# A four-layer graph network on one core: hyperedge weights by one-hot products, the nodes' own rows of x gathered earlier

## The chip, the cores and the metric

One core of a Trainium2 chip runs the whole network as one program. The metric is the device time of one execution in microseconds. Engines are called PE (TensorE), DVE (VectorE), ACT (ScalarE), POOL (GpSimd) and SP (SyncE, which here only issues transfers).

## The reference

Four graph layers run one after the other on x (50000 nodes of 128 numbers) with 25000 edges; each is followed by x = layernorm(x + layer(x)). The change touches the first, a hypergraph convolution used twice with a batch norm between:

```python
def _hconv(x, W, b, node_idx, edge_idx, hw):
    x = x @ W.T
    D = jax.ops.segment_sum(hw[edge_idx], node_idx, num_segments=N_NODES)
    Dinv = jnp.where(D > 0, 1.0 / D, 0.0)
    ...
    e = jax.ops.segment_sum(Binv[edge_idx][:, None] * x[node_idx], edge_idx, num_segments=N_EDGES)
    out = jax.ops.segment_sum(Dinv[node_idx][:, None] * e[edge_idx], node_idx, num_segments=N_NODES)
    return out + b
```

node_idx is the edges' source, edge_idx their destination, hw the weight of each of 10000 hyperedges. So one weight per edge is looked up, hw[edge_idx], and summed over each node; only the first 10000 destinations are hyperedges, and a larger index is clamped to the last. The other layers (graph attention, an aggregation with two dense layers, and a filter network over edge_attr) are not touched, but a part of the filter network runs beside this layer.

## The kernel before

The 25000 edges are padded to 196 tiles of 128, and four tiles make a group; so every stream over edges has 49 groups. Edges are sorted by destination in a first phase. The source phase sorts them again, by source, while POOL gathers each edge's row of x into early_x (196 indirect transfers, one for 128 rows). Phases are separated by a barrier over all engines.

In a stream each engine runs its own queue in order. `pipelined(eng, last, steps)` writes the queue of one engine out: in iteration q it makes, for each step (n, step) in the order of the list, that step for group q + n. Buffers have four slots, and `free(q)`, `done(q)`, `two_behind(q)` are the semaphore values that stand for "the slot of group q is free", "group q is done" and so on. What sets the order is thus the list of steps of each engine.

**First edge stream** (edge_stream with E, name e1, tiles e_...). PE turns four tiles of early_x (e_ps_x), DVE makes one running sum over 512 columns that starts anew where the flags e_seg_going say so (the scan e_seg_sums, L2733), PE turns it back (e_ps_b), ACT scales it into e_res, SP stores it to ED and loads the flags of later groups, one row of 512 numbers spread over 128 partitions. Beside this POOL makes 196 indirect transfers of one number per partition, early_hw (the weights of the edges in source order, L1166). When its 49 scans are done DVE sorts one more list (e_words, L157, L158, in turns with PE), casts it into coli, waits for the weights, copies them to e_split, and from them makes the inverse sums that go into colf (L1199 to L1212). PE turns e_split between.

**Second node stream** (node_stream, layer 2, name n2, tiles n_...). POOL's queue holds three kinds of indirect transfers, four of each for a group: n_x (rows of ED for nodes in source order), n_own (the nodes' own rows of x), and the scatter of n_res into X:

```python
if g < r.iters:
    r.gather_group(pool, g, x, T["ED"], EI, x_turned)
    pool.wait_ge(xb_ready, free(g))
    for t in range(g * U, g * U + U):
        gather(pool, own[:, g % SLOTS, t % U, :], A["x"], S.coli[:, NOD, t:t + 1]
               ).then_inc(own_in[g % SLOTS], 16)
```

Gathers run eight groups ahead of scatters. PE turns n_x, DVE scans it (n_seg_sums), PE multiplies by the weight, DVE adds n_xb (n_own plus a bias, L1417) to give n_z and takes its statistics, ACT normalizes into n_res. Beside it, twice in an iteration, stands a step of the filter network (n_flt_...): PE L1016, L1023, L1030 and L1033, DVE n_flt_res, n_flt_cut, n_flt_hid (L1110, L1103, L1096, L1089), ACT the exponentials and logarithms; SP loads edge_attr and stores F.

gat1sum is a later phase whose POOL queue, for 49 groups, gathers four tiles and then stores the group before (FD) in one transfer.

## Time and profile before

| what | value |
|---|---|
| median of 3 executions | 5555.3 us (5552.68 to 5570.92) |
| profiled execution, its own time | 5567.96 us |
| its span | 5566.0 us |
| mean granted clock of TensorE | 0.692 of full |
| busy: PE, DVE, ACT, POOL | 55%, 60%, 43%, 66% of the span |

How to read it: a busy share is a mean over about twenty phases with different limits, so it says little by itself. The page and the trace come from one execution, of which times within the program are read. In groups by line, "idle before" is the time in which the engine stood just before these instructions, and behind it who ended the wait; "issue" is time in which it waited for nothing that the profile shows. The share of DMA is the mean busy share of the core's 16 DMA engines. The granted clock is given as a share of 2.4 GHz; 0.5 is the lower level of 1.2 GHz.

### The profile page before, as it was taken

What the parts mean: (1) busy time and instruction counts of PE and PEld (TensorE: products, weight loads), DVE (VectorE), ACT (ScalarE), POOL (GpSimd) and SP (SyncE); (2) the same over time, 40 slices, a digit from 0 to 9 for tenths busy, and PEclk for the clock granted to TensorE, in tenths of its full rate; (3) what the DMA queues carried; (4) which work ended last, traced back from release to release, by engine and by line L of the source; (5) the groups of instructions that cost most, each with busy time, mean ns of one, the idle gap of its engine ahead of it and who ended that gap; (6) DMA issues with size and microseconds to landing.
All of it is one profiled execution on the core that took longest, in us unless ns stands there. A gap on an engine that the chain in (4) does not pass through costs nothing. (4 is left out here: it accounts for less than half of the span.)

```text
span 5566.0 us, 73624 instructions
## 1 busy us (share of the span) xinstructions
PE 3073.7 (55%) x13902; PEld 2320.2 (42%) x13902; DVE 3323.1 (60%) x8911; ACT 2414.4 (43%) x8203; POOL 3699.8 (66%) x3601
## 2 busy tenths in 40 slices
PE   1114148532766667998344279764623446665665
PEld 0003048522544445776233268563422234442332
DVE  7764545464544446997366577685757745564443
ACT  0003025565433335775466423342844546564443
POOL 0577756476777777730777568477754777777777
PEclk9656556555555557999677689887765577777776
DMA  0216069786433335878676579665757843335332
GB/s 14 64 52 187 23 125 227 183 245 189 106 98 99 99 91 139 222 221 198 175 202 199 151 229 297 191 173 132 228 156 237 272 118 116 106 102 144 116 109 81
DMA packets 1239889, 850.80 MB, mean 153 GB/s; under 512 B 147629, under 2 KB 1136829, under 8 KB 1239343
## 3 DMA queue, kind: packets, MB, share of 16 engines
q1 hardware_dynamic: 940974, 542.92, 34.9%
q0 software_dynamic: 117456, 202.87, 14.5%
q10 hardware_dynamic: 181296, 103.45, 6.1%
q14 instruction: 134, 1.09, 0.1%
q8 instruction: 29, 0.48, 0.0%
HBM read 477.15 MB, written 390.02 MB: 156 GB/s over the span
## 5 line engine op out<-in xcount | busy, mean ns | idle before, releaser
L124 POOL DMA_INDIRECT att_got<-X1A,coli x392 | 419.2, 1069 | 317.5 <-DMA att_spare<-in_ident 198.4
L124 POOL DMA_INDIRECT n_x<-ED,coli x392 | 381.9, 974 | 179.5 <-issue 113.4
L2015 PE MATMUL att_d_ps_z<-Wzg,att_d_x_t 128*128 128x256 f32 x784 | 292.3, 538 | 334.1 <-ACT att_d_x_t L2025 240.4
L2015 PEld LDWEIGHTS att_d_ps_z<-Wzg,att_d_x_t 128*128 128x128 f32 x784 | 202.2, 270 | 397.5 <-DVE att_d_z L2058 194.2
L124 POOL DMA_INDIRECT early_x<-in_x,coli x196 | 202.9, 1035 | 245.7 <-ACTq L86 183.2
L124 POOL DMA_INDIRECT coli<-in_src_list,coli x196 | 244.5, 1248 | 71.7 <-issue 62.7
L124 POOL DMA_INDIRECT gat1sum_kept<-F,coli x196 | 203.3, 1037 | 124.3 <-POOLq L88 65.0
L124 POOL DMA_INDIRECT e_x<-HS,coli x196 | 204.5, 1043 | 108.7 <-issue 56.7
L1089 DVE TENSOR_SCALAR n_flt_cut<-n_flt_ps,n_flt_be 128x256 f32<-128x256 f32 x98 | 47.4, 484 | 377.8 <-PE n_flt_ps L1023 377.8
L128 POOL DMA_INDIRECT H<-gat1rows_res,coli x196 | 209.0, 1066 | 89.6 <-issue 89.0
L128 POOL DMA_INDIRECT X<-gat_res,coli x196 | 199.7, 1019 | 83.0 <-issue 56.7
L124 POOL DMA_INDIRECT att_got<-H,coli x196 | 207.8, 1060 | 70.2 <-issue 56.4
L124 POOL DMA_INDIRECT gin_x<-X,coli x196 | 208.0, 1061 | 59.7 <-issue 59.4
L1373 PE MATMUL n_ps_x<-identity,n_x 128*128 128x128 f32 x392 | 96.4, 394 | 270.7 <-DMA n_x<-ED,coli 266.3
L128 POOL DMA_INDIRECT X<-gin_res,coli x196 | 204.8, 1045 | 59.7 <-issue 58.8
L128 POOL DMA_INDIRECT out<-sch_res,coli x196 | 201.6, 1028 | 59.7 <-issue 59.4
L124 POOL DMA_INDIRECT sch_x<-X,coli x196 | 198.7, 1014 | 59.8 <-issue 59.1
L128 POOL DMA_INDIRECT X<-n_res,coli x196 | 193.4, 987 | 67.0 <-issue 58.5
L124 POOL DMA_INDIRECT early_hw<-in_hw,coli x196 | 185.9, 948 | 73.2 <-issue 62.6
L2318 DVE COPY att_terms<-att_got 128x32 f32 (+3 forms) x147 | 24.7, 202 | 348.5 <-DMA att_got<-X1A,coli 233.9
L124 POOL DMA_INDIRECT n_own<-in_x,coli x196 | 185.1, 945 | 59.7 <-issue 58.2
L1857 PE MATMUL dense_ps_o<-W2x,dense_elu 128*128 128x132 f32 x1568 | 202.4, 283 | 1.5 <-DVE dense_res L1925 1.5
(507 smaller groups left out, 11385.3 us busy)
## 6 DMA issues: line engine op xcount, KB each, us to landing
X1A<-dense_rows SPq DMA_DIRECT2D x98, 272.0 KB
H<-dense_res SPq DMA_DIRECT2D x98, 264.0 KB
RAW<-gat1sum_sums ACTq DMA_DIRECT2D x49, 520.0 KB
gat1rows_rows<-RAW SPq DMA_DIRECT2D x49, 520.0 KB
e_seg_going<-going SPq DMA_DIRECT2D x98, 256.0 KB
ED<-e_res SPq DMA_DIRECT2D x98, 256.0 KB
n_seg_going<-goingN SPq DMA_DIRECT2D x98, 256.0 KB
dense_rows<-X SPq DMA_DIRECT2D x98, 256.0 KB
```

Source lines behind the costliest of these rows:

```text
L124: return pool.indirect_dma_start(out, None, table, bass.IndirectOffsetOnAxis(ap=index, axis=0))
L128: return pool.indirect_dma_start(table, bass.IndirectOffsetOnAxis(ap=index, axis=0), values, None, bounds_check=rows - 1, oob_is_err=False)
L1089: dve.tensor_scalar(self.cut1[:, s], self.ps_1[s % 2][:, 0:n], self.be1[:, 0:1], CAP, ALU.add, ALU.min).then_inc(self.cut1_ready, 1)
L1373: t = pe.transpose(ps_x[:, u * P:(u + 1) * P], x[:, s, u, :], S.ident[:])
L1857: t = pe.matmul(ps_o[:, u, 0:H2W], elu[:, s, c, u * P:(u + 1) * P], S.W2x[:, c, :], start=(c == 0), stop=(c == 1))
L2015: t = pe.matmul(self.ps_z[s % 2][:, u, :], self.x_t[:, s, u * P:(u + 1) * P], self.S.Wzg[:], start=True, stop=True)
L2318: t = dve.tensor_copy(terms[:, k, :, bass.ds((i * SLOTS + s) * U, U)], got[:, s, k, :, C:C + 2 * H].rearrange("p u k -> p k u"))
```

## The change

Three things are changed. (1) The source phase no longer makes column indices HYP for the weights. It splits each hyperedge number into its low 7 bits and the rest, as two rows of numbers, and stores them to a new table, hyper. (2) In the first edge stream the weights are no longer gathered. They stand in SBUF as e_table, 128 x 79. For each group SP loads the two rows of digits, each spread over 128 partitions; DVE compares the low digit with the partition's number (one_hot, e_hot, 128x512); PE multiplies e_table by it (look_up, e_ps_h, 79x512); DVE keeps of the 79 rows the one that the high digit names (take, e_taken); PE sums it over the partitions into one row of a 98x256 matrix (count, e_ps_m). (3) POOL's queue there now gathers the nodes' own rows of x, e_own, and stores each group to a new table XO. The second node stream loads n_own from XO with one dense transfer of SP for a group.

POOL's queue at the first edge stream; before, with the end of the source phase ahead of it:

```order
L594 UNCONDITIONAL_BRANCH
L124 DMA early_x<-in_x,coli 128x128 x196
L86 UNCONDITIONAL_BRANCH
L87 ISA
L1162 UNCONDITIONAL_BRANCH
L124 DMA early_hw<-in_hw,coli 128x1 x196
L86 UNCONDITIONAL_BRANCH
L87 ISA x2
```

and now:

```order
L1191 UNCONDITIONAL_BRANCH
L124 DMA e_own<-in_x,coli 128x128 x8
L1204 DMA XO<-e_own 128x4x128
L124 DMA e_own<-in_x,coli 128x128 x4
L1204 DMA XO<-e_own 128x4x128
L124 DMA e_own<-in_x,coli 128x128 x4
```

The one run of 196 narrow gathers has become 49 groups of four wide gathers (e_own), each followed, one group later, by a store to XO.

POOL's queue in the second node stream, before, where the first scatter stands:

```order
L124 DMA n_x<-ED,coli 128x128 x4
L124 DMA n_own<-in_x,coli 128x128 x4
L124 DMA n_x<-ED,coli 128x128 x4
L124 DMA n_own<-in_x,coli 128x128 x4
L128 DMA X<-n_res,coli 50176x128 x4
L124 DMA n_x<-ED,coli 128x128 x4
L124 DMA n_own<-in_x,coli 128x128 x4
```

and now, from its beginning:

```order
L119 DMA n_spare<-in_ident 1x16x1 x4
L124 DMA n_x<-ED,coli 128x128 x32
L128 DMA X<-n_res,coli 50176x128 x4
L124 DMA n_x<-ED,coli 128x128 x4
L128 DMA X<-n_res,coli 50176x128 x4
L124 DMA n_x<-ED,coli 128x128 x4
```

n_own is gone from it; 32 gathers of n_x stand ahead of the first scatter, and then four gathers and four scatters alternate. n_own now stands in SP's queue, one transfer a group, ahead of the flags.

PE's queue in the first edge stream, before (e_ps_x turns, e_ps_b turns back):

```order
L1225 MATMUL e_ps_x<-identity,early_x 128x128 x8
L1234 MATMUL e_ps_b<-identity,e_seg_sums 128x128 x4
L1225 MATMUL e_ps_x<-identity,early_x 128x128 x4
L1234 MATMUL e_ps_b<-identity,e_seg_sums 128x128 x4
L1225 MATMUL e_ps_x<-identity,early_x 128x128 x4
```

and now, with e_ps_h the look-up and e_ps_m the count:

```order
L1288 MATMUL e_ps_b<-identity,e_seg_sums 128x128 x4
L1279 MATMUL e_ps_x<-identity,early_x 128x128 x4
L1305 MATMUL e_ps_m<-e_taken,e_pick 98x256 x2
L1299 MATMUL e_ps_h<-e_hot,e_table 79x512
L1288 MATMUL e_ps_b<-identity,e_seg_sums 128x128 x4
L1279 MATMUL e_ps_x<-identity,early_x 128x128 x4
L1305 MATMUL e_ps_m<-e_taken,e_pick 98x256 x2
L1299 MATMUL e_ps_h<-e_hot,e_table 79x512
```

Each group has a count and a look-up more; they stand behind the two sets of transposes.

The diff, cut to its core:

```diff
         "sort_signs_t": np.ascontiguousarray(signs_t),
         "ident": np.eye(P, dtype=np.float32),
+        "number": r[:, None].astype(np.float32),
...
-        cols = [S.coli[:, a, :] for a in (EI, HYP, NOD, SCN)]
+        cols = [S.coli[:, a, :] for a in (EI, NOD, SCN)]
...
             columns_of(dve, step, turned, psT, cols, 3)
+            step(dve.tensor_scalar(digits[:, 0, :], hyper[:], P - 1, None, ALU.bitwise_and),
+                 dve.tensor_scalar(digits[:, 1, :], hyper[:], 7, None, ALU.logical_shift_right))
+            step(dve.tensor_copy(digits_f[:], digits[:]))
+            marks["digits"] = step.n
...
-            sp.wait_ge(lined, 16)
+            sp.wait_ge(stage, marks["digits"])
+            sp.dma_start(T["hyper"].rearrange("k (p f) -> p k f", p=P), digits_f[:]).then_inc(lined, 16)
+            sp.wait_ge(lined, 32)
...
+            digits = f.sb("digits", [P, SLOTS, 2, U * P])
+            hot = f.sb("hot", [P, 2, U * P])
+            taken = f.sb("taken", [HYPER_COLS, 2, U * P])
+            table, number = f.sb("table", [P, HYPER_COLS]), f.sb("number", [P, 1])
+            pick = f.sb("pick", [HYPER_COLS, 2 * HALF_T - 1])
+            own = f.sb("own", [P, SLOTS, U, C])
+            ps_h = f.ps("ps_h", [P, U * P])
...
+                sp.dma_start(table[:], A["hw"]).then_inc(given, 16)
+                sp.dma_start(number[:], A["number"]).then_inc(given, 16)
+                for m in (hot_ready, looked, taken_ready, counted):
+                    sp.sem_inc(m, SLOTS)
...
-            pipelined(sp, r.iters, [(0, store), (8, load_flags), *(norm.sync_steps(sp) if norm else [])])
+            def load_digits(i, s):
+                q = i * SLOTS + s
+                sp.wait_ge(taken_ready, free(q))
+                for k in range(2):
+                    sp.dma_start(digits[:, s, k, :], T["hyper"][k:k + 1, bass.ds(q * (U * P), U * P)]
+                                 .to_broadcast([P, U * P])).then_inc(digits_in[s], 16)
+
+            pipelined(sp, r.iters, [(0, store), (8, load_flags), *([(9, load_digits)] if E else []), *(norm.sync_steps(sp) if norm else [])])
...
-                for t in range(EDGE_TILES):
-                    gather(pool, E.hw[:, t:t + 1], A["hw"], S.coli[:, HYP, t:t + 1]).then_inc(picked, 16)
-                pool.wait_ge(picked, 16 * EDGE_TILES)
+                for q in range(EDGE_GROUPS + 1):
+                    if q < EDGE_GROUPS:
+                        s = q % SLOTS
+                        if q >= SLOTS:
+                            pool.wait_ge(put[s], (q // SLOTS) * 16)
+                        for t in range(q * U, q * U + U):
+                            gather(pool, own[:, s, t % U, :], A["x"], S.coli[:, NOD, t:t + 1]).then_inc(got[s], 16)
+                    if q >= 1:
+                        s = (q - 1) % SLOTS
+                        pool.wait_ge(got[s], ((q - 1) // SLOTS + 1) * (16 * U))
+                        pool.dma_start(groups_of(T["XO"])[q - 1], own[:, s]).then_inc(put[s], 16)
+                for s in range(SLOTS):
+                    pool.wait_ge(put[s], 16 * stores_of(EDGE_GROUPS, s))
...
 
-            pipelined(dve, r.iters, [(3, add_up), *(norm.vector_steps(dve) if norm else [])])
+            def one_hot(i, s):
+                q = i * SLOTS + s
+                dve.wait_ge(digits_in[s], (i + 1) * 32)
+                dve.wait_ge(looked, two_behind(q))
+                dve.tensor_scalar(hot[:, s % 2], digits[:, s, 0, :], number[:], None, ALU.is_equal).then_inc(hot_ready, 1)
+
+            def take(i, s):
+                q = i * SLOTS + s
+                dve.wait_ge(looked, done(q))
+                dve.wait_ge(counted, two_behind(q))
+                dve.scalar_tensor_tensor(taken[:, s % 2], digits[0:HYPER_COLS, s, 1, :], number[0:HYPER_COLS, :],
+                                         ps_h[0:HYPER_COLS, :], ALU.is_equal, ALU.mult).then_inc(taken_ready, 1)
+
+            if E:
+                dve.memset(pick[:], 0.0).then_inc(cleared, 1)
+                dve.wait_ge(cleared, 1)
+                dve.memset(pick[:, HALF_T - 1:HALF_T], 1.0).then_inc(cleared, 1)
+                dve.wait_ge(given, 32)
+            pipelined(dve, r.iters, [(3, add_up), *([(6, one_hot), (5, take)] if E else []), *(norm.vector_steps(dve) if norm else [])])
...
             dve.wait_ge(stage, step.n)
-            dve.wait_ge(picked, 16 * EDGE_TILES)
-            step(dve.tensor_copy(split[:], E.hw[:].rearrange("e (p h) -> e h p", h=2)))
-            marks["split"] = step.n
-            dve.wait_ge(turned, 2)
+            dve.wait_ge(counted, r.iters + SLOTS)
             step(dve.tensor_copy(line[:], ps_m[0:HALF_T, 1, 0:2 * P]))
             step(dve.tensor_tensor_scan(run[:], E.going[0:HALF_T, :], line[:], 0.0, ALU.mult, ALU.add))
             marks["run"] = step.n
-            dve.wait_ge(turned, 3)
+            dve.wait_ge(turned, 2)
             step(dve.tensor_copy(over[:], ps_m[0:HALF_T, 0, 0:1]))
...
             if not E:
                 pipelined(pe, r.iters, [(2, back), (4, turn)])
                 return
-            for q in range(-4, r.iters):
-                if 0 <= q + 2 < r.iters:
-                    back((q + 2) // SLOTS, (q + 2) % SLOTS)
-                if q + 4 < r.iters:
-                    turn((q + 4) // SLOTS, (q + 4) % SLOTS)
+
+            def look_up(i, s):
+                q = i * SLOTS + s
+                pe.wait_ge(hot_ready, done(q))
+                pe.wait_ge(taken_ready, behind(q))
+                pe.matmul(ps_h[0:HYPER_COLS, :], table[:], hot[:, s % 2], start=True, stop=True).then_inc(looked, 1)
+
+            def count(i, s):
+                q = i * SLOTS + s
+                pe.wait_ge(taken_ready, done(q))
+                for h in (2 * q, 2 * q + 1):
+                    t = pe.matmul(ps_m[0:HALF_T, 1, 0:2 * P], pick[:, HALF_T - 1 - h:2 * HALF_T - 1 - h],
+                                  taken[:, s % 2, h % 2 * 2 * P:(h % 2 + 1) * 2 * P], start=(h == 0),
+                                  stop=(h == HALF_T - 1), skip_group_check=True)
+                t.then_inc(counted, 1)
+
+            pe.wait_ge(given, 32)
+            pe.wait_ge(cleared, 2)
+            for q in range(-6, r.iters):
+                for n, part in ((2, back), (4, turn), (4, count), (6, look_up)):
+                    if 0 <= q + n < r.iters:
+                        part((q + n) // SLOTS, (q + n) % SLOTS)
             pe.wait_ge(loaded, 32)
             sorter.tensor(pe, stage, S.ident[:])
             turn_columns(pe, stage, marks["places"], turned, ps_m, places, 1, 1, S.ident[:])
-            pe.wait_ge(stage, marks["split"])
-            for h in range(2):
-                t = pe.transpose(ps_m[0:HALF_T, 1, h * P:(h + 1) * P], split[:, h, :], S.ident[:])
-            t.then_inc(turned, 1)
             pe.wait_ge(stage, marks["run"])
             pe.matmul(ps_m[0:HALF_T, 0, 0:1], E.match[0:HALF_T, 0:HALF_T], run[:, SORT_F - 1:SORT_F],
...
@@ -1335,7 +1402,12 @@
             def store(i, s):
                 r.store(sp, i, s, (res, groups_of(T["HS"])))
 
-            run(sp, [*([(0, store)] if first else []), (8, load_flags)], beside.sync_steps(sp))
+            def load_own(i, s):
+                q = i * SLOTS + s
+                sp.wait_ge(xb_ready, free(q))
+                sp.dma_start(own[:, s], groups_of(T["XO"])[q]).then_inc(own_in[s], 16)
+
+            run(sp, [(0, store) if first else (8, load_own), (8, load_flags)], beside.sync_steps(sp))
...
@@ -1352,10 +1424,6 @@
                 g = q + ahead
                 if g < r.iters:
                     r.gather_group(pool, g, x, T["ED"], EI, x_turned)
-                    pool.wait_ge(xb_ready, free(g))
-                    for t in range(g * U, g * U + U):
-                        gather(pool, own[:, g % SLOTS, t % U, :], A["x"], S.coli[:, NOD, t:t + 1]
-                               ).then_inc(own_in[g % SLOTS], 16)
...
             def add_bias(i, s):
                 q = i * SLOTS + s
-                dve.wait_ge(own_in[s], (i + 1) * (16 * U))
+                dve.wait_ge(own_in[s], (i + 1) * 16)
...
+           "ED": (EP + P, C), "XO": (EP, C), "hyper": (2, SORT_N), "HS": (EP, C), "X1": (NP_, C), "X1A": (NP_, C + 2 * HEADS), "H2": (NP_, H2W),
```

## Rows read from the trace of the kernel before

**Rows 1.** Timeline, edge stream's end: start, length, engine, line, operation [idle before <-releaser].

```profile
564.44 0.27 DVE L1188 COPY e_words<-early_places 128x256 int32<-128x256 int32 x1
...
652.48 0.36 DVE L305 CAST coli<-e_ps_m 128x196 int32<-128x196 f32 x1 [0.85 <-PE e_ps_m L317]
...
710.22 0.26 DVE L1196 COPY e_split<-early_hw 128x196 f32<-128x196 f32 x1 [57.38 <-DMA early_hw<-in_hw,coli]
...
711.30 0.42 DVE L1199 COPY e_line<-e_ps_m 98x256 f32<-98x256 f32 x1 [0.82 <-PE e_ps_m L1250]
...
717.86 0.36 DVE L1212 COPY colf<-e_ps_m 128x196 f32<-128x196 f32 x1 [0.75 <-PE e_ps_m L1257]
```

**Rows 2.** By tile: duration ns min/median/max, first and last start, edge stream.

```profile
L124 POOL DMA_INDIRECT early_hw<-in_hw,coli x196: 940/944/1147, 459.6 to 707.1; - x196
...
L2733 DVE TENSOR_TENSOR_SCAN e_seg_sums<-e_seg_going,e_seg_sums,e_ps_x x49: 1278/1280/1281, 467.2 to 563.2; 128x512 f32<-128x512 f32 x49
```

**Rows 3.** Windows: length, busy us (count) by engine, granted clock, DMA share, GB/s.

```profile
467.00:565.00 98.00, 65.56 (x380) 54.75 (x380) 63.15 (x51) 53.34 (x189) 74.14 (x79) 0.79 0.82 246
...
1376.00:1475.00 99.00, 69.02 (x238) 49.88 (x238) 51.80 (x165) 39.05 (x108) 75.00 (x79) 0.60 0.42 106
1475.00:2075.00 600.00, 387.04 (x1248) 276.61 (x1248) 275.38 (x901) 225.31 (x624) 457.30 (x469) 0.53 0.39 98
3231.00:3540.00 309.00, 302.62 (x1555) 265.35 (x1556) 218.15 (x243) 102.69 (x143) 242.64 (x245) 0.98 0.98 289
```

**Rows 4.** Groups by line, 1475 to 2075: busy us, mean ns | idle before.

```profile
L128 POOL DMA_INDIRECT X<-n_res,coli x160 | 157.8, 986 | 48.8 <-issue 48.5 <-ACT n_res L937 0.3
L124 POOL DMA_INDIRECT n_x<-ED,coli x153 | 152.5, 996 | 46.6 <-issue 46.6
...
L1373 PE MATMUL n_ps_x<-identity,n_x 128*128 128x128 f32 x156 | 41.5, 418 | 187.1 <-DMA n_x<-ED,coli 187.1
```

**Rows 5.** Windows of n_seg_sums alone; the scan is its VectorE operation.

```profile
1387.00:1474.00 87.00, 12.41 (x57) 12.07 (x56) 9.38 (x8) 0.59 0.42 107
1474.00:2073.00 599.00, 74.03 (x312) 71.08 (x312) 49.22 (x40) 0.53 0.39 98
```

**Rows 6.** Timeline, second node stream, its last full iteration.

```profile
2066.97 0.48 DVE L1089 TENSOR_SCALAR n_flt_cut<-n_flt_ps,n_flt_be 128x256 f32<-128x256 f32 x1 [6.55 <-PE n_flt_ps L1023]
...
2070.06 1.06 PE L1023 MATMUL n_flt_ps<-n_flt_e_t,n_flt_w 128*128 128x256 f32 x2
...
2071.25 0.48 DVE L1089 TENSOR_SCALAR n_flt_cut<-n_flt_ps,n_flt_be 128x256 f32<-128x256 f32 x1 [2.75 <-PE n_flt_ps L1023]
...
2072.82 1.26 DVE L2733 TENSOR_TENSOR_SCAN n_seg_sums<-n_seg_going,n_seg_sums,n_ps_x 128x512 f32<-128x512 f32 x1
...
2074.77 0.67 DVE L1417 SCALAR_TENSOR_TENSOR n_xb<-n_own,n_bias 128x512 f32<-128x512 f32 x1
...
2079.41 0.48 DVE L1089 TENSOR_SCALAR n_flt_cut<-n_flt_ps,n_flt_be 128x256 f32<-128x256 f32 x1 [2.65 <-PE n_flt_ps L1023]
```

**Rows 7.** POOL's groups in the later phase gat1sum, then FD by tile.

```profile
L124 POOL DMA_INDIRECT gat1sum_kept<-F,coli x196 | 203.3, 1037 | 124.3 <-POOLq L88 65.0 <-issue 59.3
...
L2603 POOL DMA_DIRECT2D FD<-gat1sum_kept x49: 787/804/817, 3243.4 to 3536.0; - x49
```

**Rows 8.** DMA queues and issues: first 467 to 565, then 3231 to 3540.

```profile
q1 hardware_dynamic: 30462, 24.00, 80.0%
...
ED<-e_res SPq DMA_DIRECT2D x46, 256.0 KB
e_seg_going<-going SPq DMA_DIRECT2D x45, 256.0 KB
...
q1 hardware_dynamic: 58800, 38.54, 48.9%
q0 software_dynamic: 10192, 25.71, 25.9%
...
gat1sum_rows<-XS SPq DMA_DIRECT2D x49, 256.0 KB
```

More of the change, by code:

```diff
@@ L394 @@
 KD, SF, RF, BINV, DINV = range(5)
-SRC, SCD, PERM, DST, SCL, EI, HYP, NOD, SCN, HI, SRC2 = range(11)
+SRC, SCD, PERM, DST, SCL, EI, NOD, SCN, HI, SRC2 = range(10)
+HYPER_COLS = -(-N_HYPER // P)
 class Tables:
@@ L408, in __init__ @@
         self.own_terms = sb("own_terms", [P, EDGE_TILES, 2])
-        self.coli = sb("coli", [P, 11, EDGE_TILES], I32)
+        self.coli = sb("coli", [P, 10, EDGE_TILES], I32)
         self.joins = sb("joins", [HALF_T, 2, EDGE_TILES])
@@ L442, in __init__ @@
         self.x = sb("early_x", [P, EDGE_TILES, C])
-        self.hw = sb("early_hw", [P, EDGE_TILES])
         self.going = sb("early_going", [P, SORT_F])
@@ L581, in source_phase @@
         key, off, prv, nxt, new = (f.sb(n, [P, SORT_F]) for n in ("key", "off", "prv", "nxt", "new"))
-        arr = f.sb("arr", [P, 4, SORT_F])
+        arr = f.sb("arr", [P, 3, SORT_F])
+        hyper, digits = f.sb("hyper", [P, SORT_F], I32), f.sb("digits", [P, 2, SORT_F], I32)
+        digits_f = f.sb("digits_f", [P, 2, SORT_F])
         lastpos = f.sb("lastpos", [P, SORT_F], I32)
@@ L621, in _ @@
                  dve.tensor_copy(arr[:, 0, :], bits[:, 0, 1, :]),
-                 dve.tensor_scalar(arr[:, 1, :], bits[:, 1, 1, :], float(N_HYPER - 1), None, ALU.min),
-                 dve.tensor_copy(arr[:, 2, :], key[:]),
-                 dve.scalar_tensor_tensor(arr[:, 3, :], key[:], -SKIP, E.last[:], ALU.add, ALU.mult))
-            step(dve.tensor_scalar(arr[:, 3, :], arr[:, 3, :], SKIP, None, ALU.add))
+                 dve.tensor_scalar(hyper[:], bits[:, 1, 1, :], float(N_HYPER - 1), None, ALU.min),
+                 dve.tensor_copy(arr[:, 1, :], key[:]),
+                 dve.scalar_tensor_tensor(arr[:, 2, :], key[:], -SKIP, E.last[:], ALU.add, ALU.mult))
+            step(dve.tensor_scalar(arr[:, 2, :], arr[:, 2, :], SKIP, None, ALU.add))
             marks["arr"] = step.n
             columns_of(dve, step, turned, psT, cols, 3)
+            step(dve.tensor_scalar(digits[:, 0, :], hyper[:], P - 1, None, ALU.bitwise_and),
+                 dve.tensor_scalar(digits[:, 1, :], hyper[:], 7, None, ALU.logical_shift_right))
+            step(dve.tensor_copy(digits_f[:], digits[:]))
+            marks["digits"] = step.n
         @block.tensor
@@ L1128, in edge_stream @@
             places = f.sb("places", [P, 1, SORT_F])
-            split = f.sb("split", [P, 2, HALF_T])
-            line, run = f.sb("line", [HALF_T, SORT_F]), f.sb("run", [HALF_T, SORT_F])
-            some, safe = f.sb("some", [HALF_T, SORT_F]), f.sb("safe", [HALF_T, SORT_F])
+            digits = f.sb("digits", [P, SLOTS, 2, U * P])
[5 more added lines that the diff above has]
+            ps_h = f.ps("ps_h", [P, U * P])
+            given, hot_ready, looked, taken_ready, counted, cleared = (f.sem(n) for n in (
+                "given", "hot_ready", "looked", "taken_ready", "counted", "cleared"))
+            digits_in, got, put = f.sems("digits_in"), f.sems("got"), f.sems("put")
+            line, run, some, safe = (seg.going[0:HALF_T, s, h * SORT_F:(h + 1) * SORT_F]
+                                     for s in range(2) for h in range(2))
             over = f.sb("over", [HALF_T, 1])
             ps_m = f.ps("ps_m", [P, 2, 512])
-            loaded, stage, turned, picked = (f.sem(n) for n in ("loaded", "stage", "turned", "picked"))
+            loaded, stage, turned = (f.sem(n) for n in ("loaded", "stage", "turned"))
         else:
@@ L1210, in _ @@
             marks["inverse"] = step.n
-            dve.wait_ge(turned, 4)
+            dve.wait_ge(turned, 3)
             dve.tensor_copy(S.colf[:, DINV, :].rearrange("e (p h) -> e h p", h=2),
@@ L3347, in lay_out @@
         src_list=src_p.reshape(-1, 1),
-        hw=np.ascontiguousarray(a["L0_gnn_hyperedge_weight"].reshape(-1, 1)),
+        hw=turned(padded(a["L0_gnn_hyperedge_weight"], HYPER_COLS * P).reshape(HYPER_COLS, P)),
         L0_W1T=turned(a["L0_gnn_W1"]), L0_W2T=turned(a["L0_gnn_W2"]),
```

1 line of the change is left out of this document (removed).

## Prediction

> **What bounds the kernel now.** I read the engine shares of the page first: no engine is busy over two thirds of the span, so the phases have to be read one by one. The change touches two, the first edge stream (names beginning with e_, until 718 us) and the second node stream (names beginning with n_, its groups from before 1376 to after 2079 us).
>
> In the first edge stream the timeline of its end shows two chains. VectorE makes its 49 scans from 467.2 us on and begins the sort at 564.44 us, and its last cast of the sort ends at 652.84 us, 88.4 us later. Then it stands 57.4 us, until the last of the 196 four-byte gathers of the weights has landed, which POOL made from 459.6 to 707.1 us. From e_line (711.30 us) to the end of the copy into colf (718.22 us) are another 6.9 us [rows 1, 2]. So here the queue of POOL sets the end, not the loop, which is over 150 us before it. The loop itself runs on transfers: in its 98 us the DMA engines are 0.82 busy at 246 GB/s [rows 3].
>
> In the second node stream POOL is the bound. Between 1475 and 2075 us it makes 469 transfers in 600 us [rows 3], three kinds in equal parts (n_x, n_own, the scatter of n_res); two of the kinds are 996 and 986 ns busy with 0.30 us of issue ahead of each, and POOL waits 0.3 us for another engine with them. TensorE waits 187.1 us for gathered n_x [rows 4]. Twelve such transfers make a group. The scans give the pace: 39 intervals in 599 us, 15.4 us each. Before 1474 us, when POOL made no stores yet but gathers alone and ran eight groups ahead, seven intervals took 87 us, 12.4 us each [rows 5]. The last full iteration, after the last gather, shows the same from inside: from n_flt_cut at 2066.97 to n_flt_cut at 2079.41 are 12.44 us, two filter steps of 4.3 us that pass from VectorE to TensorE and back, and some 4 us of scan, n_xb and the like between them [rows 6]. That is the floor under POOL.
>
> **The change part by part.**
> *Node stream.* POOL loses 196 of 588 transfers. Eight are left in a group: four at 0.996 + 0.30 and four at 0.986 + 0.30 us, 10.3 us, less than 12.4. So the ring of VectorE and TensorE becomes the bound: 39 intervals × (15.4 − 12.4) = 117 us less. The other nine intervals and the tail were already on that floor. I put the gain at 117 us. The dense load of n_own goes to SP's queue, ahead of the flags and of the filter's loads; it waits for n_xb of four groups before, which ends 2.6 us after the start of the scan, 1.4 us after the end that the flags wait for anyway [rows 6]. Behind it stand the edge_attr loads, wanted only in the second filter step, so I cost it at nothing; if that cover were gone it would cost up to 1.4 us an iteration, 69 us. DMA is 0.39 busy there [rows 3], so the 256 KB a group that arrive densely instead of by gather change nothing.
>
> *Edge stream, POOL.* 196 gathers of four bytes become 196 gathers of 512 bytes and 49 stores of 256 KB. The same pattern stands in the later phase gat1sum, 196 gathers and 49 stores; the stores of FD begin from 3243.4 to 3536.0 us, 6.1 us a group, with the DMA engines 0.98 busy [rows 3, 7]. Two groups of gathers come ahead of the first store; begun at 459.6 us, the queue is through at 459.6 + 12 + 48 × 6.1 = 764 us, some 768 with the last landing. That alone is a floor for the phase: 768 against 718, +50 us.
>
> *Edge stream, the look-up.* Each group adds to VectorE one_hot (128x512) and take (79x512). No such row is there; n_xb, 128x512 too, is 0.67 us, and n_flt_cut, 256 columns out of PSUM, doubled would be 0.96 [rows 6]; I take 0.7 and keep 1.0 as the upper end. With the scan at 1.26 us a group is 2.7 to 3.3 us of VectorE. TensorE gets a product of 512 columns and two of 256. Two of 256 take 1.06 us in a stretch whose clock was mostly the lower level [rows 3, 6]. With the two sets of four transposes, 512 columns each like the rest, a group is 4 × 1.06 = 4.2 us there, and at 2.4 GHz half of it. Both are less than what follows.
>
> *Edge stream, transfers.* SP now loads two more rows of 512 numbers spread over 128 partitions, 256 KB each, per group. By the queue table 46 stores and 45 flag loads take 80.0% of 16 engines for 98 us, 1254 engine-us, 13.8 for each 256 KB; in gat1sum, beside POOL's gathers, 3 × 49 transfers of that size (two of rows, one of spread keys) take 48.9% of 16 × 309, or 16.4 each [rows 8]. POOL's four gathers and a store take 25.9% of 16 × 309 / 49 = 26.1 engine-us a group, 4.3 per us at its own pace of 6.1 us [rows 8]. SP's four transfers a group then need 55 to 66 engine-us. Sixteen engines at 0.93, between the 0.82 of this loop and the 0.98 of gat1sum but nearer to gat1sum, where POOL works like this too, give 14.9 per us, of which 10.6 are left for SP: 5.2 to 6.2 us a group; I take 5.6, on the side of this loop's own 13.8. The first six steps only load: three transfers, about 4 us each, 24 us in all. The loop ends at 467 + 24 + 46 × 5.6 = 749 us, where it now ends at 564. Then nothing hides the sort: + 88.4 + 6.9 = 844 us, against 718.2: 126 us more. The wait for the weights (57.4 us, and e_split with its transposes, 1.1 us) is gone, and this is in the sum. The bounds on the step: 4.2 us (TensorE at the lower clock) and 6.2 us (16.4 a transfer, all in lockstep with POOL); the loop then ends between 467 + 20 + 46 × 4.2 = 680 and 776 us, and the phase costs +57 to +153 us.
>
> The Trainium skill, DMA: Bandwidth & Descriptors, Specifications, gives a fabric ceiling of 435 GB/s and about 358 GB/s of HBM for a core. By the second figure the 1.57 MB of a group would be an estimate of 4.4 us, hardly more than TensorE needs, and the phase would cost some 66 us more instead of 126. The highest mean of a stretch here is 289 GB/s at a share of 0.98 [rows 3], so the trace does not bear it out for pieces of this size, and I stay with engine time.
>
> *The rest.* The source phase gets three more vector operations and a store of 256 KB; it ends with POOL's 196 gathers of early_x, behind which VectorE stands, so I cost this at nothing; uncovered it would be three operations of 256 columns at 0.27 to 0.42 us [rows 1] and 13.8 / 16 = 0.9 us of all engines, some 2 us. One column of four less to transpose there is as small.
>
> Sum: −117 + 126 = +9 us. Against the profiled execution's own 5568.0 us (span 5566.0) that is 5577; that execution lies 12.7 us above the median of 5555.3, and from the median I get 5564 us. A measurement of this kernel can tell 0.3%, 17 us, from no change, so the forecast is: no change that can be told. Two large terms cancel; the step at which they do so exactly is 5.4 us.
>
> **The rivals.**
> *Transfers keep up (faster).* The step of the edge stream is 4.2 to 4.8 us, bound by TensorE or near it. For it: gat1sum shows that 0.98 of the engines can be had with POOL at its pace, and at 13.8 a transfer that gives 55 / (15.7 − 4.3) = 4.8 us. Against it: this loop, from SP's four slots, has no more than 0.82 now [rows 3]. It ends at 680 to 708 us, the phase costs +57 to +85 us, and the sum is −60 to −32: 5495 to 5523 us. The two figures of the Trainium skill, DMA: Bandwidth & Descriptors, Specifications, point to this case.
> *The spread rows are slow (slower).* Place: the digit loads of SP in the edge stream. All 128 partitions read one row of 2 KB, three such streams instead of one. For it: transfers with such a stream among them cost 16.4 engine-us beside gathers, against 13.8 without [rows 8]. If a transfer takes 16.4 or more, or the share stays at 0.82, the step is 6.2 us, the loop goes in lockstep with POOL and ends at 776 to 795 us, the phase costs +153 to +172, and the sum is +36 to +55: 5591 to 5610 us. It decides from a step of 5.8 us on, where the sum passes 17 us.
> *The node stream gives more or less.* If TensorE's clock rose to 2.4 GHz for longer (granted 0.53 to 0.60 of full now [rows 3]), the stream would fall to POOL's 10.3 us: another 39 × 2.1 = 82 us or more, 5480 us. Against it: the stretch that already ran without the wait for POOL had 0.60. If instead SP's new wait holds up the filter's loads, 1 us an iteration costs 48 us: 5612 us.
> *The change does not shorten the node stream at all* would need another queue at 15 us there; nothing in the rows shows one.
>
> **How the numbers follow.** Forecast (sum between −17 and +17, step 5.1 to 5.7): 0.38. Transfers keep up: 0.28. Spread rows slow: 0.25. Node stream gives more: 0.05, less: 0.04. So faster by over 0.3% 0.33, within 0.3% 0.38, slower 0.29. The forecast's own range is 5547 to 5581 us; with both large rivals, less the outer part of each, 5505 to 5605 us.
>
> **What would show it.** Right, if the profile after has scans of n_seg_sums 12.4 us apart to the end, POOL idle for some 2 us a group there, and a wait of TensorE for n_x that is gone; in the edge stream scans 5.2 to 6.0 us apart, DMA engines over 0.9 busy, the last scan near 749 us, the first sort operation right behind it, no wait before e_line, and POOL done before VectorE, near 768 us. The look-up step is wrong if VectorE or TensorE, and not a DMA, ends most waits of that loop; the floor of the node stream is wrong if its scans are closer than 12 us or POOL still never waits.

## The result, and the profile after

The changed kernel takes 5483.8 us, the median of 4 runs (5482.1 to 5485.9), against 5556.9 us before (4 runs, 5552.7 to 5570.9). The ratio is 0.9864, with a 95% interval of 0.9846 to 0.9882: 73 us less, clearly faster. Forecast were 5564 us and no change that can be told, with a range from 5505 us; the time lies below it, 80 us under the forecast. Its profiled execution took 5485.9 us, with a span of 5484.2 us, against 5566.0 before.

First the edge stream. The windows of the changed kernel (columns as in [rows 3]: length, busy us of PE, its weight load, DVE, ACT and POOL, granted clock, DMA share, GB/s) for the middle of the loop and for the sort behind it:

```profile
482.00:664.00 182.00, 130.56 (x620) 81.44 (x618) 103.86 (x133) 49.57 (x175) 138.14 (x149) 0.95 1.03 336
671.00:757.00 86.00, 10.28 (x30) 4.33 (x30) 68.55 (x261) 0.76 (x3) 66.98 (x71) 0.51 0.32 96
```

The DMA share is 1.03 at 336 GB/s, where the loop of before had 0.82 and 246 and the later gat1sum 0.98 and 289 [rows 3]. (The share adds up the times of packets; over 1 they must overlap.) TensorE's granted clock is 0.95, so it ran mostly at its upper level of 2.4 GHz. By tile (minimum, median and maximum in ns, first and last start in us), here are the scan, the two new vector operations, and POOL's transfers:

```profile
L2801 DVE TENSOR_TENSOR_SCAN e_seg_sums<-e_seg_going,e_seg_sums,e_ps_x x49: 1265/1270/1280, 476.6 to 668.3; 128x512 f32<-128x512 f32 x49
```

```profile
L1226 DVE TENSOR_SCALAR e_hot<-e_digits,e_number x49: 485/486/720, 468.0 to 663.3; 128x512 f32<-128x512 f32 x49
L1232 DVE SCALAR_TENSOR_TENSOR e_taken<-e_digits,e_number,e_ps_h x49: 725/736/742, 472.5 to 665.7; 79x512 f32<-79x512 f32 x49
```

```profile
L124 POOL DMA_INDIRECT e_own<-in_x,coli x196: 938/945/1167, 459.3 to 752.3; - x196
L1204 POOL DMA_DIRECT2D XO<-e_own x49: 797/804/995, 468.9 to 755.8; - x49
```

49 scans from 476.6 to 668.3 us are 3.99 us a step. I had forecast 5.6, and a last scan near 749. POOL's stores are (755.8 - 468.9) / 48 = 5.98 us apart, as forecast (6.1). The waits of the middle of the loop (us in total, times, longest):

```profile
ACT e_res L1345 <- DMA ED<-e_res: 116.6, 39, 4.7
DVE e_hot L1226 <- DMA e_digits<-hyper: 77.5, 44, 3.5
PEld e_ps_h L1299 <- DVE e_hot L1226: 65.6, 36, 3.4
```

VectorE waits for the digits to land, and ScalarE for a slot of e_res, whose store has not landed. TensorE's waits for e_hot and e_taken follow from VectorE's. Then the end of the phase, to be laid beside [rows 1]; the timeline has start, length, engine, line, operation and the idle time before it:

```profile
669.48 0.27 DVE L1245 COPY e_words<-early_places 128x256 int32<-128x256 int32 x1
```

```profile
755.78 0.80 POOL L1204 DMA_DIRECT2D XO<-e_own  x1 [1.72 <-DMA e_own<-in_x,coli]
...
757.12 0.36 DVE L305 CAST coli<-e_ps_m 128x196 int32<-128x196 f32 x1 [0.85 <-PE e_ps_m L317]
757.57 0.42 DVE L1253 COPY e_seg_going<-e_ps_m 98x256 f32<-98x256 f32 x1
...
764.12 0.36 DVE L1266 COPY colf<-e_ps_m 128x196 f32<-128x196 f32 x1 [0.75 <-PE e_ps_m L1324]
```

The sort starts at 669.48 us, right behind the last scan, and ends at 757.48; the wait of 57.4 us for the weights is gone, and e_line stands as the copy into e_seg_going (L1253). The phase's last vector operation ends at 764.48, against 718.22 before: 46.3 us more, where 126 was forecast. POOL issued its last store at 755.78, so the two queues end almost together.

Now the node stream. The scans' windows, to be laid beside [rows 5], and POOL's groups and main waits, beside [rows 4]:

```profile
1427.00:1520.00 93.00, 14.33 (x66) 14.06 (x67) 11.46 (x9) 0.65 0.60 137
1520.00:2005.00 485.00, 72.41 (x320) 70.33 (x319) 50.59 (x40) 0.58 0.44 118
```

```profile
L128 POOL DMA_INDIRECT X<-n_res,coli x168 | 176.6, 1051 | 139.7 <-ACT n_res L946 93.8 <-issue 46.0
L124 POOL DMA_INDIRECT n_x<-ED,coli x160 | 154.0, 962 | 48.7 <-issue 48.7
```

```profile
DVE n_flt_cut L1098 <- PE n_flt_ps L1032: 220.9, 84, 2.7
...
POOL X L128 <- ACT n_res L946: 93.8, 39, 7.2
```

The last 39 intervals run from the scan at 1521.2 to the one at 2004.0 us: 482.8 us, 12.38 each, against 599.3 before. That is 116.5 us less, where 117 was forecast. POOL now waits for ScalarE's n_res, 93.8 us in 520; before it was 0.3 in 600. The first nine intervals are shorter too, 93.7 us against 107.6. One by one the first five are 5.1, 10.4, 9.3, 8.9 and 10.9 us, where they were 7.7, 13.8, 12.4, 11.4 and 12.5; the other four are 12.3 us on average now and 12.4 before. The windows around the third and fourth interval now, and of the third before:

```profile
1440.00:1450.00 10.00, 6.58 (x30) 4.38 (x29) 6.08 (x19) 3.61 (x9) 7.56 (x9) 0.84 0.91 140
1450.00:1461.00 11.00, 7.93 (x36) 5.36 (x35) 8.14 (x27) 4.11 (x12) 4.39 (x5) 0.81 0.56 129
```

```profile
1387.00:1399.00 12.00, 6.22 (x21) 4.61 (x21) 5.16 (x17) 1.80 (x5) 8.95 (x11) 0.59 0.35 95
```

The rows of ED now arrive sooner (POOL makes 32 gathers ahead of its first scatter, not 64), and TensorE's granted clock was 0.84 and 0.81 there instead of 0.59. So 12.4 us was read at a clock near 0.6, and the two intervals of about 9 us went with more of the upper level. What raised the clock there, and how much of the gain is its doing, no run shows.

In all the scans of this stream span 576.6 us instead of 706.9, 130.3 less.

| stretch of the profiled execution | before, us | after, us | difference |
|---|---|---|---|
| start of the program to the end of the first edge stream | 718.2 | 764.5 | +46.3 |
| on to the start of the second node stream | 633.9 | 648.0 | +14.1 |
| second node stream, to its last scatter | 761 | 632 | -129 |
| all that follows, to POOL's last transfer | 3446 | 3433 | -13 |

The second and fourth rows belong to phases that the change does not touch. In the other eight kernels run below, what follows the last scatter takes between 3426 and 3443 us, with no order in it, so I read nothing into the fourth row. The second is less clear. The stretch between the starts of the two node streams is 606 to 616 us in the five others that hold the look-up (618 after), and 602 to 606 in the three that do not (604 before). So some of the +14 may belong to the change; nothing that was run shows why. Left are +46 and -129, -83 us. The two profiled executions are 82 us apart; the medians are 73 apart, as the profiled execution before was one of the longest of its kernel.

### The profile page after: what moved, and what is told of

Same layout as the page of the kernel before. It is cut to its first block and busy times, and to the rows that moved or that the text cites. A ratio compares the mean times of both kernels' runs of the same rounds, so it can differ in the third digit from the quotient of the medians.

```text
span 5484.2 us, 74653 instructions
## 1 busy us (share of the span) xinstructions
PE 3112.0 (57%) x14192; PEld 2332.8 (43%) x14192; DVE 3377.7 (62%) x9012; ACT 2413.8 (44%) x8203; POOL 3536.8 (64%) x3454
## 5 line engine op out<-in xcount | busy, mean ns | idle before, releaser
L124 POOL DMA_INDIRECT coli<-in_src_list,coli x196 | 230.1, 1174 | 70.1 <-issue 63.7
L124 POOL DMA_INDIRECT e_own<-in_x,coli x196 | 188.9, 964 | 69.9 <-issue 59.4
L1449 PE MATMUL n_ps_o<-n_w,n_seg_sums 128*128 128x128 f32 x784 | 172.3, 392 | 46.6 <-ACT n_res L1520 46.6
```

What stands on the lines that cost most here:

```text
L124: return pool.indirect_dma_start(out, None, table, bass.IndirectOffsetOnAxis(ap=index, axis=0))
L1449: t = pe.matmul(ps_o[s % 2][:, u * C:(u + 1) * C], seg.sums[:, s, u * P:(u + 1) * P], w[:], start=True, stop=True)
```

## The experiments

Two terms make the result, and the one that was mis-sized is the step of the edge stream's loop. What sets 3.99 us? Two theories were tested. An engine-us is one DMA engine busy for one us.

**D**, transfers. A transfer of SP of 256 KB costs some 13.2 engine-us and sixteen engines give some 16.5 per us, of which POOL takes 4. From the queues of the changed kernel, 482 to 664 us (packets, MB, share of the 16 engines; then transfers by table):

```profile
q1 hardware_dynamic: 40998, 45.36, 77.7%
q0 software_dynamic: 6200, 15.66, 25.1%
...
e_digits<-hyper SPq DMA_DIRECT2D x85, 256.0 KB
ED<-e_res SPq DMA_DIRECT2D x44, 256.0 KB
e_seg_going<-going SPq DMA_DIRECT2D x43, 256.0 KB
```

77.7% of 16 x 182 us over 44 stores, 43 flag loads and 85 digit loads is 13.2 each, and 25.1% of 16 is 4.0 per us for POOL.

**R**, the ring. VectorE and TensorE pass one_hot, look_up, take and count to each other, and that takes 4.0 us whatever the transfers do.

**1. The look-up alone.** POOL does nothing in the first edge stream, and the second node stream gathers n_own as before.

```diff
             if E:
-                for q in range(EDGE_GROUPS + 1):
...
+                pass
...
-            run(sp, [(0, store) if first else (8, load_own), (8, load_flags)], beside.sync_steps(sp))
+            run(sp, [*([(0, store)] if first else []), (8, load_flags)], beside.sync_steps(sp))
...
                     r.gather_group(pool, g, x, T["ED"], EI, x_turned)
+                    pool.wait_ge(xb_ready, free(g))
+                    for t in range(g * U, g * U + U):
+                        gather(pool, own[:, g % SLOTS, t % U, :], A["x"], S.coli[:, NOD, t:t + 1]
+                               ).then_inc(own_in[g % SLOTS], 16)
```

> Only the look-up by one-hot products; POOL is idle in the first edge stream, and the second node stream gathers n_own itself as before. Theory D (transfers set the 4.0 us step of that loop: an SP transfer of 256 KB costs 13.2 engine-us there and the 16 engines give 16.5 per us): four transfers need 52.8 / 16.5 = 3.2 us, the last scan is near 630 us, the phase ends near 730 us (764 in the changed kernel, 718 before), the node stream is back at 15.4 us: total about 5556.9 + 12 = 5569 us. Rival R (the ring between VectorE and TensorE sets 4.0 us, whatever the transfers do): last scan near 668 us, phase end near 764, total about 5603 us.

Measured: 5578.9 us, ratio to before 1.003 (1.0017 to 1.0042). The scan by tile, and the loop's middle:

```profile
L2787 DVE TENSOR_TENSOR_SCAN e_seg_sums<-e_seg_going,e_seg_sums,e_ps_x x49: 1269/1270/1281, 475.7 to 637.7; 128x512 f32<-128x512 f32 x49
```

```profile
485.00:635.00 150.00, 121.95 (x609) 76.17 (x608) 101.53 (x130) 49.71 (x175) 0.00 (x0) 0.99 0.99 299
```

```profile
q1 hardware_dynamic: 41239, 44.76, 99.1%
```

The step is (637.7 - 475.7) / 48 = 3.37 us, near D's 3.2 and far from R's 4.0: without POOL's traffic the loop is faster though no operation of VectorE or TensorE is gone. The DMA share is 0.99 with SP alone, so the engines are as good as full. The 169 transfers of that window cost 14.1 engine-us each, not 13.2, which puts the step somewhat over D's number. TensorE's clock rose too, from 0.95 to 0.99, but its busy time for a group fell only from 2.9 to 2.8 us, so the clock cannot make up 0.6 us of the step.

**2. The nodes' own rows alone.** The weights are still gathered, first; then POOL gathers e_own and stores XO.

```diff
                 for t in range(EDGE_TILES):
                     gather(pool, E.hw[:, t:t + 1], A["hw"], S.coli[:, HYP, t:t + 1]).then_inc(picked, 16)
-                pool.wait_ge(picked, 16 * EDGE_TILES)
+                for q in range(EDGE_GROUPS + 1):
...
+                        pool.dma_start(groups_of(T["XO"])[q - 1], own[:, s]).then_inc(put[s], 16)
```

> Only the nodes' own rows moved: POOL gathers the 196 weights as before, then gathers e_own and stores XO, and the second node stream loads n_own densely. POOL needs 248 us for the weights and 49 x 6.0 us for the rows: the phase ends near 1005 us instead of 718, +287; the node stream gives back 130: total about 5557 + 157 = 5714 us. If the rows went faster when no stream of SP runs beside them (5.2 us a group instead of 6.0), the phase would end near 965 us, total 5674.

Measured: 5710.9 us, ratio 1.0277 (1.0256 to 1.0299).

```profile
L1179 POOL DMA_DIRECT2D XO<-e_own x49: 787/804/841, 717.2 to 993.5; - x49
```

The stores run from 717.2 to 993.5 us, 5.76 us apart with nothing of SP beside them; so POOL's pace is almost its own, and SP's streams beside it cost it 4% (5.98). The look-up alone costs 18 us and this half alone costs 150, yet together they give 73: the look-up takes the weights out of POOL's queue, and the own rows take their place instead of standing behind them.

**3. Digits loaded once.** The loads of the digits leave the loop.

```diff
             def load_digits(i, s):
                 q = i * SLOTS + s
-                sp.wait_ge(taken_ready, free(q))
...
+            if E:
+                for s in range(SLOTS):
+                    load_digits(0, s)
-            pipelined(sp, r.iters, [(0, store), (8, load_flags), *([(9, load_digits)] if E else []), *(norm.sync_steps(sp) if norm else [])])
+            pipelined(sp, r.iters, [(0, store), (8, load_flags), *(norm.sync_steps(sp) if norm else [])])
...
-                dve.wait_ge(digits_in[s], (i + 1) * 32)
+                dve.wait_ge(digits_in[s], 32)
```

> The changed kernel, but only the digits of the first four groups are loaded and used for all 49, so the weights summed are not those of the other groups; every operation of the engines is still there. Theory D: two transfers instead of four, 26.4 / (16.5 - 4.3) = 2.2 us, so the loop falls to what TensorE is busy, about 3.0 us a step, last scan near 620 us. Rival R: the step stays at 4.0 us, last scan at 668 us. By D the sort then ends near 715 us and POOL's queue, through at 757 us, holds the phase: it ends near 760 us and the total falls by only 4 us, to 5480; by R the total is 5484. If POOL's transfers were slowed by SP's, its step would fall from 6.0 to 5.2 us too, POOL would end near 720 us, and the total would be near 5445.

Measured: 5465.9 us, ratio 0.9826 (0.9810 to 0.9843).

```profile
L2804 DVE TENSOR_TENSOR_SCAN e_seg_sums<-e_seg_going,e_seg_sums,e_ps_x x49: 1266/1280/1281, 477.6 to 600.8; 128x512 f32<-128x512 f32 x49
```

```profile
485.00:600.00 115.00, 115.00 (x622) 79.94 (x621) 102.98 (x132) 50.72 (x179) 91.22 (x99) 1.00 0.97 289
```

The step is 2.57 us; R is out. TensorE is now busy 115.0 of 115.0 us at a clock of 1.00, and the others wait for it more than for transfers:

```profile
ACT e_res L1348 <- PE e_ps_b L1291: 49.9, 35, 1.5
...
ACT e_res L1348 <- DMA ED<-e_res: 14.2, 9, 2.8
DVE e_seg_sums L2804 <- PE e_ps_x L1282: 11.1, 38, 0.4
```

That is TensorE's floor, which I had put at 3.0 from the busy time of the changed kernel. The DMA engines are nearly full as well (0.97), so the floor of the transfers lies close to it here. The total fell by 18 us, not 4: POOL's last store is at 748.3 us instead of 755.8, and the phase, held by it, ended some 12 us sooner.

**4. Digits as bf16.** They are whole numbers of 127 at most, which bf16 holds exactly, and a group's two rows lie side by side, so that one spread transfer of 256 KB brings both.

```diff
-                for k in range(2):
-                    sp.dma_start(digits[:, s, k, :], T["hyper"][k:k + 1, bass.ds(q * (U * P), U * P)]
-                                 .to_broadcast([P, U * P])).then_inc(digits_in[s], 16)
+                sp.dma_start(digits[:, s].rearrange("p k e -> p (k e)").bitcast(F32),
+                             T["hyper"][:, bass.ds(q * (U * P), U * P)].to_broadcast([P, U * P])).then_inc(digits_in[s], 16)
```

> The changed kernel with the digits as bf16, the two rows of a group side by side, so that SP loads them in one spread transfer of 256 KB instead of two. Theory D: three transfers, 39.6 / (16.5 - 4.3) = 3.2 us a step, last scan near 630 us, sort ended near 717 us. The phase is held by POOL to about 760 us: total 5480 us, 4 less than the changed kernel. Rival R: step 4.0, total 5484. A third way: operations that read bf16 are slower on VectorE, and the step is over 3.6 us.

Measured: 5474.5 us, ratio 0.9835 (0.9818 to 0.9851).

```profile
L2802 DVE TENSOR_TENSOR_SCAN e_seg_sums<-e_seg_going,e_seg_sums,e_ps_x x49: 1265/1270/1281, 473.4 to 620.0; 128x512 f32<-128x512 f32 x49
```

```profile
485.00:615.00 130.00, 113.03 (x580) 71.83 (x579) 97.07 (x125) 46.75 (x164) 102.92 (x111) 1.00 1.03 338
```

The step is 3.05 us at a share of 1.03, again D (3.2). The interval of its ratio overlaps that of the changed kernel, so the gain of 9 us is not proved by itself: VectorE's chain ends 48 us sooner (716.2 us), but POOL's last store is still at 749.0.

**5 and 6. One gather of four put back.** If two queues of nearly the same length hold the phase, shortening one is worth little, and shortening both is worth much. So the fourth tile of each group's n_own is gathered in the second node stream again, where POOL has 2 us a group to spare; once with the bf16 digits and once without.

```diff
+OWN_EARLY = 3
...
-                        for t in range(q * U, q * U + U):
+                        for t in range(q * U, q * U + OWN_EARLY):
                             gather(pool, own[:, s, t % U, :], A["x"], S.coli[:, NOD, t:t + 1]).then_inc(got[s], 16)
...
+                        pool.dma_start(groups_of(T["XO"])[q - 1][:, 0:OWN_EARLY], own[:, s, 0:OWN_EARLY]).then_inc(put[s], 16)
...
                     r.gather_group(pool, g, x, T["ED"], EI, x_turned)
+                    pool.wait_ge(xb_ready, free(g))
+                    for t in range(g * U + OWN_EARLY, g * U + U):
+                        gather(pool, own[:, g % SLOTS, t % U, :], A["x"], S.coli[:, NOD, t:t + 1]
+                               ).then_inc(own_late[g % SLOTS], 16)
```

> The changed kernel with the three-and-one split of the n_own gathers alone, the digits still in two f32 loads. POOL is through near 700 us, but VectorE's chain (last scan 668, sort, 9 us) still ends near 760 us and holds the phase: total as the changed kernel, 5484 us, perhaps 4 us less because POOL moves a quarter less. If the phase were held by POOL alone, it would be 5440 us. If the node stream lost by the fifth gather, 5520 us or more.

Measured: 5480.1 us, ratio 0.9857 (0.9842 to 0.9872), the same as the changed kernel. POOL's last store is at 710.9 us, but the copy into colf ends at 760.6.

> The bf16 digits, and one of the four gathers of n_own in a group put back into the second node stream (three are made in the first edge stream and stored, 192 KB a group). POOL in the edge stream: 3 gathers of 1.26 and a store of 1.1 us, 4.9 us a group, through near 700 us instead of 750. VectorE's chain (616 + 86 + 9) ends near 716 us and now holds the phase, which ends some 35 us before that of digits_bf16. POOL in the node stream: 10.45 + 1.27 = 11.7 us, under 12.4, so the step stays at 12.4 there. Theory D (two queues side by side in the edge stream, the longer one counts; 12.4 us of VectorE and TensorE in the node stream): total 5474.5 - 35 = 5440 us. Rival: POOL also waits there for n_res (2.3 us a group now), so that the fifth gather comes on top, the step is 13.2 to 13.7 and 40 to 60 us are lost again: 5480 to 5500 us.

Measured: 5428.3 us, ratio 0.9768 (0.9755 to 0.9781), the fastest of all; its interval lies clear of the changed kernel's.

```profile
L1206 POOL DMA_DIRECT2D XO<-e_own x49: 772/794/923, 466.0 to 696.7; - x49
```

```profile
714.97 0.36 DVE L1268 COPY colf<-e_ps_m 128x196 f32<-128x196 f32 x1 [0.75 <-PE e_ps_m L1326]
```

```profile
1480.00:1960.00 480.00, 363.66 (x1238) 259.50 (x1236) 273.90 (x894) 224.78 (x623) 331.81 (x333) 0.60 0.44 118
```

```profile
POOL X L128 <- ACT n_res L949: 38.2, 19, 7.3
```

The phase ends with VectorE's chain, at 715.33 us, 3 us before where it ended in the kernel before, although it now holds three quarters of the own rows too. In the node stream POOL still waits 38.2 us for n_res in 480, and the scans are 12.36 us apart (1468.5 to 1950.5 us, 39 intervals): the floor there holds for a POOL that needs 11.7 us a group. So bf16 alone gave 9 us, the split alone 4, and both 56, of which 49 lie in this phase (its end at 715.33 instead of 764.48 us). By their intervals the two small ones cannot be told from nothing; the third can.

**7 and 8. Was the loop of before bound by transfers?** My prediction had let its DMA share of 0.82 count as what such a loop gets from the engines. Two edits of the kernel before test this, one with a third transfer a group and one with a single one.

```diff
+            def load_more(i, s):
+                q = i * SLOTS + s
+                sp.wait_ge(more_in[s], (i + 1) * 16)
+                sp.dma_start(more[:, s], T["going"][:, bass.ds(q * (U * P), U * P)].to_broadcast([P, U * P])).then_inc(more_in[s], 16)
...
-            pipelined(sp, r.iters, [(0, store), (8, load_flags), *(norm.sync_steps(sp) if norm else [])])
+            pipelined(sp, r.iters, [(0, store), (8, load_flags), *([(9, load_more)] if E else []), *(norm.sync_steps(sp) if norm else [])])
```

and, for the single one:

```diff
-            pipelined(sp, r.iters, [(0, store), (8, load_flags), *(norm.sync_steps(sp) if norm else [])])
+            if E:
+                for s in range(SLOTS):
+                    load_flags(0, s)
+            pipelined(sp, r.iters, [(0, store), *([] if E else [(8, load_flags)]), *(norm.sync_steps(sp) if norm else [])])
```

> The kernel before, in whose first edge stream SP loads the flags of each group a second time, into a buffer that nobody reads: three transfers of 256 KB a group instead of two, at 2.0 us a step and a DMA share of 0.82 before. Theory S (the share of 0.82 was what this loop can get from the engines; the error was not there): 41.4 / 13.1 = 3.2 us a step, share still near 0.82. Theory D (the loop of before was held by VectorE, TensorE and ScalarE in turn, and left a fifth of the engines unused; with more asked for they give 16.5 per us): 41.4 / 16.5 = 2.5 us, share near 1.0. The total stays within 0.3% either way, as POOL's weight gathers hold the phase to 708 us.

> The kernel before, in whose first edge stream the flags of the first four groups are used for all 49, so the running sums are cut at the wrong places; one transfer a group instead of two. Theory D: the loop was held by the ring of the engines, the step stays between 1.8 and 2.0 us and the share falls to near 0.45. Theory S (transfers held it): the step falls towards the scan's own 1.3 us plus its start, 1.4 us, the last scan comes near 535 us. The total stays the same either way.

Measured: 5562.1 and 5553.5 us, one run each, inside the 5548.9 to 5569.4 us of the kernel before: POOL's weight gathers hold the phase. The scans, the loop's middle and SP's queue, with the third transfer first:

```profile
L2746 DVE TENSOR_TENSOR_SCAN e_seg_sums<-e_seg_going,e_seg_sums,e_ps_x x49: 1278/1280/1282, 465.8 to 584.7; 128x512 f32<-128x512 f32 x49
```

```profile
470.00:540.00 70.00, 45.42 (x224) 37.40 (x224) 35.83 (x28) 29.63 (x104) 52.91 (x57) 0.67 0.97 310
```

```profile
q1 hardware_dynamic: 21194, 21.64, 94.4%
```

That is 12.7 engine-us for each of 83 transfers. Then with a single one:

```profile
L2737 DVE TENSOR_TENSOR_SCAN e_seg_sums<-e_seg_going,e_seg_sums,e_ps_x x49: 1278/1280/1280, 465.1 to 532.7; 128x512 f32<-128x512 f32 x49
```

```profile
470.00:540.00 70.00, 50.68 (x369) 39.53 (x367) 64.44 (x67) 54.10 (x191) 53.22 (x56) 0.97 0.65 185
```

Here each theory is right once. With three transfers the step is 2.48 us and the share rises to 0.97, so 0.82 was no limit of the engines; this is D's number (2.5), and S's 3.2 is out. But with one transfer the step falls to 1.41 us, as S had it and D not: the loop of before did wait for its transfers, while a fifth of the engines' time was unused. One and two transfers a group leave the engines partly idle (0.65, 0.82), three and more fill them (0.97 here, 0.99 in experiment 1). What a transfer waits for in the first two cases, the way of a store until its slot is free again or something else, no run here separates; TensorE's granted clock, 0.97 with one transfer, 0.79 with two [rows 3] and 0.67 with three, changed along with it and was not tried apart either.

## Why the prediction was wrong, point by point

*The node stream* was right in mechanism, and in size for the stretch that the sum took. Over the 39 intervals 117 us were forecast and 116.5 measured, the floor of 12.4 us holds, and what it named as the sign, a POOL that waits some 2 us a group, is there (93.8 us in 42 groups). It said that the other nine intervals were on that floor already; they gave 13.9 us more, most of it in five intervals of 5.1 to 10.9 us at the start, partly at a higher clock. The rival in which the clock rises (0.05) may have come true for these few groups, and for no others. One reading was wrong: POOL did make stores before 1474 us, its scatters begin at 1435.1. The scans were 12.4 us apart there even so, as the gathers of n_x stood eight groups ahead. The dense load of n_own costs nothing that can be seen.

*POOL in the edge stream* was right: 6.1 us forecast, 5.98 measured, last store 755.8.

*The look-up on the engines* was close where it counted: one_hot 0.49 and take 0.74 us, where 0.7 was taken for each. TensorE was not: I took the lower clock level and 4.2 us a group, and made that a bound on the step. The clock rose to 0.95, and the two sets of transposes, the look-up and the count are about 3.0 us a group busy there (130.56 us for 44 groups). So the lower end of the step, 4.2 us, stood too high, and with it the range and the faster rival's best case of 5495 us.

*The step that failed is "Edge stream, transfers".* It priced four transfers at 55 to 66 engine-us and left SP 10.6 per us, from a share of 0.93; that gave 5.6 us. Measured: 52.8 engine-us, a share of 1.03 and 12.4 per us for SP, which make 4.3 us; over the whole loop, its faster end included, it was 3.99. About half of the miss is the share and the rest the price of a transfer with the choice of 5.6 inside 5.2 to 6.2: at the measured 13.2 a transfer but 10.6 per us the step would be 5.0. The share came from reading the shares of two neighbouring loops as if they were ceilings, and the price from taking a step between the 13.8 of this loop and the 16.4 that gat1sum showed. The 0.82 of this very loop was the worst guide: experiment 7 shows it rising to 0.97 as soon as one more transfer was asked for. The step was 1.6 us too long, 46 times, 74 us; with the filling at the start 80 us of the 126. The rest of that sum (the sort uncovered, 88.4 forecast and 88.0 measured from its first operation to its last cast; and 7.0 us behind it, where 6.9 were forecast) was right. That the whole forecast is off by the same 80 us is partly chance: the 13 us more from the node stream and the 13 from the end of the program are made up for by the +14 between the node streams and by the profiled execution before, which was 11 us over its median.

*The rival "transfers keep up"* was the one that came true, and was given 0.28. Its mechanism fits, except that TensorE at the lower clock was not its bound; its price was 4.2 to 4.8 us, and the time lies 11 us below its best case. The highest mean rate I had seen was 289 GB/s, and I let that speak against more; the changed loop moved 336. The Trainium skill, DMA: Bandwidth & Descriptors, Specifications, puts about 358 GB/s of HBM on a core, from which the prediction had an estimate of 4.4 us; the trace comes out nearer to that than to my 5.6, at 336 GB/s, under that figure. *The spread rows are slow*: no. With three spread streams a transfer costs 13.2 engine-us beside POOL and 14.1 without it, with two 12.7 (experiment 7), and with one 13.8; none comes near 16.4.

## What to carry to other kernels

A DMA share below 1 in a loop with few transfers in flight (0.82 here) need not be what the engines can give, even where the loop waits for its transfers; so price added transfers once by the share seen and once by full engines, and let the second weigh more when the change puts more in flight. Where two queues of a phase will end close together (here 757 and 764 us), look for the pair of edits that shortens both: alone they gave 9 and 4 us, together 56. And when work moves from a queue that is the bound into a phase with other work, compute the end of each queue there, not the sum of the work.

## What the runs showed of the hardware that was not expected

- The share of the sixteen DMA engines, as the profile counts it, goes over 1: 1.03 at 336 GB/s in the loop of the changed kernel.
- POOL's transfers are hardly slowed by a full DMA system: 5.98 us for four gathers of 128 rows and a store of 256 KB beside four SP transfers a step, 5.76 alone.
- TensorE's granted clock in the first edge stream was 0.79 before, 0.93 to 1.00 in the kernels whose loop also held the look-up, 0.67 with a third transfer and 0.97 with a single one and no look-up. In the node stream, with its waits between short bursts, it stayed at 0.58 to 0.60, and 12.4 us a step is read at that; at 0.81 to 0.84, in two intervals at its start, the step was 9 us.
- The price of a transfer of 256 KB in engine time is not fixed: 12.7 to 14.1 engine-us in the loops with three transfers of SP a group or more, depending on what ran beside them.
